# Chunked recurrence: products by 32-row tiles for pairs of heads, a PSUM bank of state for each sequence, and paired VectorE operations

### Which function is being tuned?

```python
def chunk_ttt_linear(q, k, v, w, b, eta, scale=1.0):     # q, k, v: (2, 1024, 16, 32)
    B, T, H, D = q.shape
    NC = T // CHUNK                                      # CHUNK = 16: 64 chunks
    ...
    tri = jnp.tril(jnp.ones((CHUNK, CHUNK), bool))
    S0 = jnp.zeros((B, H, D, D), q.dtype)

    def step(S, inp):
        qi, ki, vi, ei = inp
        kh = jnp.einsum('bchd,bhde->bche', ki, S)
        target = vi - ki
        mu = jnp.mean(kh, -1, keepdims=True)
        rstd = jax.lax.rsqrt(jnp.var(kh, -1, keepdims=True) + EPS)
        kh_hat = (kh - mu) * rstd
        g = w * kh_hat + b - target
        gw = g * w
        v_new = (gw - jnp.mean(gw, -1, keepdims=True) - kh_hat * jnp.mean(gw * kh_hat, -1, keepdims=True)) * rstd
        A = jnp.einsum('bchd,bshd->bhcs', qi, ki)
        A = jnp.where(tri, A, 0.0) * jnp.transpose(ei, (0, 2, 1))[:, :, None, :]
        qh = jnp.einsum('bchd,bhde->bche', qi, S) - jnp.einsum('bhcs,bshe->bche', A, v_new)
        o = qi + _ln(qh, w, b)
        S = S - jnp.einsum('bchd,bche->bhde', ki * ei[..., None], v_new)
        return (S, o)
    S_fin, o = jax.lax.scan(step, S0, (qc, kc, vc, ec))
```

### Which lines change?

- `R32` takes the place of `R64`: the products of keys with queries and with the next chunk's keys are made for a pair of heads (64 feature rows, 32 token rows) in place of four heads (128 rows, 64 columns). `am`, `cross` and the mask `tri` are half as wide.
- The products of `cross` and `am` with u use 32 x 32 tiles, four to a group.
- The state has one PSUM bank for each sequence, and the state update uses 32 rows of the keys, 64 columns and 32 columns of u. `ub`, the copy of u spread over the two sequences, and its mask `seq` are gone. ScalarE copies the state out in two instructions.
- ScalarE copies the keys' product from PSUM into `pair` before it squares it. VectorE takes both sums in one reduction over twice the elements, and scales both tensors by the inverse deviation in one product. The small product `re` moves to GpSimd.

```diff
--- before.py
+++ after.py
@@ -1115,25 +1115,25 @@
     ST, NI = NCH, NT
     STEPS, HALF = ST * NI, ST // 2
     ph = Phase(nc, "ttt")
-    bS, bQ, bA, bC = bank[0:4]
-    bH = bank[4:6]
+    bS, (bQ, bA, bC), bH = bank[0:2], bank[2:5], bank[5:7]
     G = KC
-    R64 = HG * TTT
-    tri, seq = ph.sb("tri", [P, R64]), ph.sb("seq", [P, 2])
+    R64, R32, NP = HG * TTT, HG * TTT // 2, 2
+    tri = ph.sb("tri", [P, R32])
     w_row, w2 = ph.sb("w_row", [P, G, DH]), ph.sb("w2", [P, G, DH])
-    zero = ph.sb("zero", [P, 2 * P])
+    zero = ph.sb("zero", [P, P])
     KQ = ph.sb2("KQ", [P, 2, B, ST, G, R64])
     kk = ph.sb2("kk", [P, ST, G, HG, DH])
     te = ph.sb2("te", [P, ST, G, DH + 1])
     qh = ph.sb2("qh", [P, ST, G, DH])
-    S = ph.sb("S", [P, G, B, DH])
-    am, cross = ph.sb("am", [P, G, R64]), ph.sb("cross", [P, G, R64])
-    u, ub = ph.sb("u", [P, G, DH]), ph.sb("ub", [P, G, B, DH])
-    c1, c2, c3, c4, c5, c6 = (ph.sb(f"c{k}", [P, G, DH]) for k in range(6))
-    eps, m, re = ph.sb("eps", [P, 1]), ph.sb("m", [P, 6, G]), ph.sb("re", [P, G])
+    S = ph.sb("S", [P, B, G, DH])
+    am, cross = ph.sb("am", [P, G, R32]), ph.sb("cross", [P, G, R32])
+    u = ph.sb("u", [P, G, DH])
+    squares, pair, scaled = (ph.sb(n, [P, 2, G, DH]) for n in ("squares", "pair", "scaled"))
+    c1, c2, c3, c4 = (ph.sb(f"c{k}", [P, G, DH]) for k in range(4))
+    eps, m, re = ph.sb("eps", [P, 1]), ph.sb("m", [P, 5, G]), ph.sb("re", [P, G])
     s = {n: nc.alloc_semaphore(name=f"ttt_{n}") for n in (
-        "consts", "zero", "eps", "w2", "s0", "S", "KH", "KS", "QS", "A", "KK", "cross", "sq", "s2", "sd", "xw", "r1", "v1", "rs", "re",
-        "t", "hat", "gw", "p", "r2", "q", "v2", "u", "ub", "am", "SU", "AU", "qh")}
+        "consts", "zero", "eps", "w2", "s0", "S", "KH", "KS", "QS", "A", "KK", "cross", "sq", "kh", "sums", "sd", "xw", "v1", "rs", "re",
+        "t", "gw", "p", "r2", "q", "v2", "u", "am", "SU", "AU", "qh")}
     cleared, in_KQ, in_te, qh_out = ([nc.alloc_semaphore(name=f"ttt_{n}{f}") for f in range(2)] for n in ("cleared", "in_KQ", "in_te", "qh_out"))
 
     def place(n):
@@ -1153,7 +1153,7 @@
     with nc.Block() as block:
         @block.sync
         def _(sp):
-            for t, src in ((tri, K["tri"]), (seq, K["seq"]), (w_row, a["ln_w"])):
+            for t, src in ((tri, K["tri"]), (w_row, a["ln_w"])):
                 sp.dma_start(t[:] if len(t.shape) < 3 else t[:].rearrange("p g d -> p (g d)"), src).then_inc(s["consts"], 16)
 
             def load(i):
@@ -1199,6 +1199,14 @@
             nc.gpsimd.memset(zero[:], 0.0).then_inc(s["zero"], 1)
             nc.gpsimd.memset(kk[0][:], 0.0).then_inc(cleared[0], 1)
             nc.gpsimd.memset(kk[1][:], 0.0).then_inc(cleared[1], 1)
+            for n in range(STEPS):
+                f, r = place(n)
+                pool.wait_ge(s["rs"], n + 1)
+                if r == 0:
+                    pool.wait_ge(in_te[f], 16 * 16 * (n // (2 * ST) + 1))
+                if n:
+                    pool.wait_ge(s["u"], n)
+                nc.gpsimd.tensor_tensor(re[:], m[:, 3], te[f][:, r, :, DH], ALU.mult).then_inc(s["re"], 1)
 
         @block.scalar
         def _(act):
@@ -1207,10 +1215,11 @@
             def deviation(n):
                 act.wait_ge(s["KH"], n + 1)
                 if n:
-                    act.wait_ge(s["r2"], n)
-                nc.scalar.activation(c2[:].rearrange("p g e -> p (g e)"), bH[n % 2][:, 0:P], ACT.Square).then_inc(s["sq"], 1)
-                act.wait_ge(s["s2"], n + 1)
-                nc.scalar.activation(m[:, 2], m[:, 1], ACT.Sqrt, scale=1.0 / DH, bias=eps[:, 0:1]).then_inc(s["sd"], 1)
+                    act.wait_ge(s["t"], n)
+                nc.scalar.copy(pair[:, 1].rearrange("p g e -> p (g e)"), bH[n % 2][:, 0:P]).then_inc(s["kh"], 1)
+                nc.scalar.activation(squares[:, 0].rearrange("p g e -> p (g e)"), bH[n % 2][:, 0:P], ACT.Square).then_inc(s["sq"], 1)
+                act.wait_ge(s["sums"], n + 1)
+                nc.scalar.activation(m[:, 2], m[:, 0], ACT.Sqrt, scale=1.0 / DH, bias=eps[:, 0:1]).then_inc(s["sd"], 1)
 
             def state(n):
                 act.wait_ge(s["SU"], n)
@@ -1218,8 +1227,10 @@
                     act.wait_ge(s["QS"], n)
                     act.wait_ge(s["KS"], n + 1)
                 else:
-                    act.wait_ge(s["s0"], 1)
-                nc.scalar.copy(S[:].rearrange("p g b e -> p (g b e)"), bS[:, 0:2 * P]).then_inc(s["S"], 1)
+                    act.wait_ge(s["s0"], B)
+                for b in range(B):
+                    last = nc.scalar.copy(S[:, b].rearrange("p g e -> p (g e)"), bS[b][:, 0:P])
+                last.then_inc(s["S"], 1)
 
             state(0)
             act.wait_ge(s["eps"], 1)
@@ -1229,7 +1240,7 @@
                 if n + 1 < STEPS:
                     act.wait_ge(s["KK"], n + 1)
                     act.wait_ge(s["KH"], n + 1)
-                    nc.scalar.copy(cross[:].rearrange("p g n -> p (g n)"), bC[:, 0:G * R64]).then_inc(s["cross"], 1)
+                    nc.scalar.copy(cross[:].rearrange("p g n -> p (g n)"), bC[:, 0:G * R32]).then_inc(s["cross"], 1)
                     deviation(n + 1)
                     state(n + 1)
                 act.wait_ge(s["AU"], n + 1)
@@ -1240,7 +1251,7 @@
         @block.vector
         def _(dve):
             nc.vector.memset(eps[:], 1e-6).then_inc(s["eps"], 1)
-            dve.wait_ge(s["consts"], 16 * 3)
+            dve.wait_ge(s["consts"], 16 * 2)
             nc.vector.tensor_tensor(w2[:], w_row[:], w_row[:], ALU.mult).then_inc(s["w2"], 1)
             dve.wait_ge(s["w2"], 1)
 
@@ -1249,47 +1260,41 @@
 
             for n in range(STEPS):
                 f, r = place(n)
-                kh = bH[n % 2][:, 0:P].rearrange("p (g e) -> p g e", g=G)
+                dve.wait_ge(s["kh"], n + 1)
+                nc.vector.tensor_tensor(squares[:, 1], pair[:, 1], w2[:], ALU.mult).then_inc(s["xw"], 1)
+                dve.wait_ge(s["xw"], n + 1)
                 dve.wait_ge(s["sq"], n + 1)
-                nc.vector.tensor_reduce(m[:, 1], c2[:], AX, ALU.add).then_inc(s["s2"], 1)
-                nc.vector.tensor_tensor(c3[:], kh, w2[:], ALU.mult).then_inc(s["xw"], 1)
-                dve.wait_ge(s["xw"], n + 1)
-                nc.vector.tensor_reduce(m[:, 4], c3[:], AX, ALU.add).then_inc(s["r1"], 1)
-                dve.wait_ge(s["r1"], n + 1)
-                nc.vector.scalar_tensor_tensor(c4[:], over_e(m[:, 4]), -1.0 / DH, c3[:], ALU.mult, ALU.add).then_inc(s["v1"], 1)
+                nc.vector.tensor_reduce(m[:, 0:2].rearrange("p k g -> p (k g)"), squares[:].rearrange("p k g e -> p (k g) e"), AX, ALU.add).then_inc(s["sums"], 1)
+                dve.wait_ge(s["sums"], n + 1)
+                nc.vector.scalar_tensor_tensor(pair[:, 0], over_e(m[:, 1]), -1.0 / DH, squares[:, 1], ALU.mult, ALU.add).then_inc(s["v1"], 1)
                 dve.wait_ge(s["sd"], n + 1)
+                if n:
+                    dve.wait_ge(s["re"], n)
                 nc.vector.reciprocal(m[:, 3], m[:, 2]).then_inc(s["rs"], 1)
                 dve.wait_ge(s["v1"], n + 1)
                 dve.wait_ge(s["rs"], n + 1)
-                nc.vector.tensor_tensor(c3[:], c4[:], over_e(m[:, 3]), ALU.mult).then_inc(s["t"], 1)
-                nc.vector.tensor_tensor(c1[:], kh, over_e(m[:, 3]), ALU.mult).then_inc(s["hat"], 1)
+                nc.vector.tensor_tensor(scaled[:], pair[:], m[:, 3].unsqueeze(1).unsqueeze(3).to_broadcast([P, 2, G, DH]), ALU.mult).then_inc(s["t"], 1)
                 if r == 0:
                     dve.wait_ge(in_te[f], 16 * 16 * (n // (2 * ST) + 1))
                 dve.wait_ge(s["t"], n + 1)
-                nc.vector.tensor_tensor(c3[:], c3[:], te[f][:, r, :, 0:DH], ALU.add).then_inc(s["gw"], 1)
-                nc.vector.tensor_tensor(re[:], m[:, 3], te[f][:, r, :, DH], ALU.mult).then_inc(s["re"], 1)
-                dve.wait_ge(s["hat"], n + 1)
+                nc.vector.tensor_tensor(c1[:], scaled[:, 0], te[f][:, r, :, 0:DH], ALU.add).then_inc(s["gw"], 1)
                 dve.wait_ge(s["gw"], n + 1)
-                nc.vector.tensor_tensor(c2[:], c3[:], c1[:], ALU.mult).then_inc(s["p"], 1)
+                nc.vector.tensor_tensor(c2[:], c1[:], scaled[:, 1], ALU.mult).then_inc(s["p"], 1)
                 dve.wait_ge(s["p"], n + 1)
-                nc.vector.tensor_reduce(m[:, 5], c2[:], AX, ALU.add).then_inc(s["r2"], 1)
+                nc.vector.tensor_reduce(m[:, 4], c2[:], AX, ALU.add).then_inc(s["r2"], 1)
                 dve.wait_ge(s["r2"], n + 1)
-                nc.vector.tensor_tensor(c5[:], c1[:], over_e(m[:, 5]), ALU.mult).then_inc(s["q"], 1)
+                nc.vector.tensor_tensor(c3[:], scaled[:, 1], over_e(m[:, 4]), ALU.mult).then_inc(s["q"], 1)
                 dve.wait_ge(s["q"], n + 1)
-                nc.vector.scalar_tensor_tensor(c6[:], c5[:], 1.0 / DH, c3[:], ALU.mult, ALU.subtract).then_inc(s["v2"], 1)
```

(48 more changed lines are left out.)

### What did one profiled run look like?

The page is one execution under the profiler, slowest core; times in us unless marked ns, Lnnn a source line. Parts: engine busy times, 40 slices in busy tenths (PEclk is TensorE's granted clock), DMA queues, the critical chain, the costliest instruction groups (busy, mean ns, idle before and its releaser), DMA issues. The chain is left out here.

```text
span 2855.3 us, 50829 instructions
## 1 busy us (share of the span) xinstructions
PE 2284.0 (80%) x19044; PEld 1967.7 (69%) x19044; DVE 1645.0 (58%) x3546; ACT 1081.9 (38%) x2084; POOL 1033.1 (36%) x809
## 2 busy tenths in 40 slices
PE   8999993888884999844444899499999999999940
PEld 6888872667663888833322677399999899999930
DVE  4556553444442788856664664355565555666658
ACT  3222222455452333322222211255555555555523
POOL 3445440222211000012220037566666566666621
PEclk9999985988985899975656999799999999999975
DMA  2111102344446365522233200223324544234137
GB/s 100 34 34 34 34 16 107 122 155 155 151 153 215 94 164 150 108 72 88 89 110 129 87 1 1 88 93 105 136 79 166 213 136 139 75 133 139 40 149 279
DMA packets 161186, 312.27 MB, mean 109 GB/s; under 512 B 67369, under 2 KB 93737, under 8 KB 146317
## 3 DMA queue, kind: packets, MB, share of 16 engines
q1 hardware_dynamic: 112893, 190.21, 20.6%
q0 software_dynamic: 44480, 115.41, 12.0%
q10 hardware_dynamic: 3680, 4.82, 0.5%
HBM read 305.22 MB, written 110.47 MB: 146 GB/s over the span
## 5 line engine op out<-in xcount | busy, mean ns | idle before, releaser
L91 PE MATMUL bank<-routed_xh,routed_guh 128*128 128x256 f32 (+1 forms) x1536 | 438.6, 286 | 28.0 <-DVE routed_xl L2106 27.9
L92 PE MATMUL bank<-routed_xh,routed_gul 128*128 128x256 f32 (+1 forms) x1536 | 438.0, 285 | 0.0
L93 PE MATMUL bank<-routed_xl,routed_guh 128*128 128x256 f32 (+1 forms) x1536 | 435.9, 284 | 0.0
L2140 DVE TENSOR_TENSOR routed_gul<-routed_guf,routed_guh 128x2816 fp32r<-128x2816 f32 x64 | 198.0, 3093 | 250.4 <-ACT routed_guh L2083 250.4
L91 PEld LDWEIGHTS bank<-routed_xh,routed_guh 128*128 128x128 f32 (+1 forms) x1536 | 281.4, 183 | 36.4 <-issue 34.0
L2024 POOL DMA_INDIRECT routed_x<-mid_x,routed_xi x132 | 277.9, 2105 | 55.8 <-issue 53.4
L93 PEld LDWEIGHTS bank<-routed_xl,routed_guh 128*128 128x128 f32 (+1 forms) x1536 | 282.8, 184 | 0.0
L92 PEld LDWEIGHTS bank<-routed_xh,routed_gul 128*128 128x128 f32 (+1 forms) x1536 | 281.1, 183 | 2.0
L2033 POOL DMA_INDIRECT mid_y<-routed_y,routed_yi x132 | 138.8, 1052 | 246.4 <-ACT routed_y L2099 223.8
L2083 ACT CAST routed_guh<-routed_guf 128x2816 fp32r<-128x2816 f32 x64 | 163.5, 2555 | 34.4 <-DMA routed_guf<-in_GU,routed_wi 32.0
L1820 POOL DMA_INDIRECT mid_slots<-moe_pair,moe_slot x96 | 99.4, 1035 | 206.3 <-DVE moe_slot L1747 177.3
(11 more groups left out here) (458 smaller groups left out, 6058.6 us busy)
## 6 DMA issues: line engine op xcount, KB each, us to landing
last_y<-mid_y SPq DMA_DIRECT2D x16, 1536.0 KB, 9.7
mid_ks<-ffn_kT SPq DMA_DIRECT2D x16, 1024.0 KB
mid_qs<-ffn_qT SPq DMA_DIRECT2D x16, 1024.0 KB
ttt_KQ<-mid_ks SPq DMA_DIRECT2D x16, 1024.0 KB, 7.3
ttt_KQ<-mid_qs SPq DMA_DIRECT2D x16, 1024.0 KB, 12.4
mid_te<-ffn_te SPq DMA_DIRECT2D x16, 264.0 KB
ttt_te<-mid_te SPq DMA_DIRECT2D x64, 66.0 KB, 5.4
gla_xT<-in_xT SPq DMA_DIRECT2D x16, 256.0 KB, 3.1
```

The costliest lines, as they stand in the source:

```text
L91: pe.matmul(out, hi(c), whi(c), start=start and c == 0, stop=False, skip_group_check=True)
L92: pe.matmul(out, lo(c), whi(c), start=False, stop=False, skip_group_check=True)
L93: last = pe.matmul(out, hi(c), wlo(c), start=False, stop=stop and c == n - 1, skip_group_check=True)
L2140: nc.vector.tensor_tensor(gul[q][:].rearrange("p a c n -> p (a c n)"), guf[q][:], guh[q][:].bitcast(F32).rearrange("p a c n -> p (a c n)") ...
```

### How fast was the old version?

| | |
|---|---|
| median of 3 runs | 2864.91 us (2851.86 to 2879.87) |
| profiled execution, its own time | 2857.09 us |
| its span | 2855.3 us |
| TensorE busy | 2284.0 us (80%), 19044 matmuls |
| VectorE busy | 1645.0 us (58%), 3546 instructions |
| ScalarE busy | 1081.9 us (38%), 2084 instructions |
| GpSimd busy | 1033.1 us (36%) |
| mean granted clock of TensorE | 0.870 |
| first to last `ttt_u` (L1285) | 918.4 to 1245.3 us |

### What was predicted before the run?

It took TensorE's record issue to bound every step: 160 records at 4.3 to 4.8 us plus 1.08 us, taken as 5.55 us. At 0.36 us x 64, 23 us more than 2864.9 gave 2888 us, 8 in 10 between 2850 and 2930.

### Did it help?

Slower: a run takes 1.4% more time than it did.

The kernel after takes 2914.48 us (median of 10 runs, 2900.99 to 2921.19) against 2876.23 us before (10 runs, 2851.86 to 2886.27, with the three of the table before among them): a ratio of 1.0141, 95% interval [1.0111, 1.0171], 38 us slower. Each ratio is taken to runs of before made beside it: their median is 2876.23 us here, 2861.26 us for the first four experiments and 2868.25 us for the last two. The profiled execution has a span of 2908.9 us.

The account below looks back on a forecast made before the run.

Parts of the forecast that it names:

- VectorE pairing: In the recurrence chain, two pairs of operations become two wide ones: 0 to 0.1 us gained a step.
- the chain from the cross products to u: L1347 matmuls, ScalarE's square, a dozen dependent VectorE operations, then u: one of two things closing a step; 4.8 us.
- TensorE's own queue: TensorE's matmuls in each step: the other thing closing a step, bounding it always after the change, at 5.4 to 5.9 us.
- some 19 steps of before without a wait for u: In a stretch of about 59 steps TensorE waits for u in 40; in the other 19 it is itself the last.
- 27 to 30 ns of issue whatever its size: Price of each small TensorE matmul record, if issue sets it: 160 records take 4.3 to 4.8 us a step.
- The 160 records: Matmul records a step of L1347, L1358, L1316 and L1352 after the change, up from 72: 4.3 to 4.8 us.
- The two matmul groups with the state: TensorE's stretch from L1302 to the idle time: takes 1.08 us a step and stays.
- the 5.55 us forecast: Step time taken for the 64 recurrence steps, from a range of 5.4 to 5.9 us, bound by TensorE.

Follow-up runs that it names:

- the first four experiments: Kernel after with: only the pairing, 1.0068; pairing plus 32-row state update, 1.0068; full-array state update back, 1.0218; most key and query load data left out, 1.0069.
- the last two: Kernel before with 88 added matmul records of zeros a step, 1.0232; kernel after with the ScalarE and VectorE chain of before, 1.0165.

### Why the time was forecast and the reason was not

The main cause of the measured 1.0141 [1.0111, 1.0171] is that TensorE runs out of instructions. The 32-row tiles raise its matmul records from 104 to 192 a step, each with a weight load beside it, and its instructions arrive in packets of 16,384 bytes that in no stretch of these traces start closer than 3.25 us, and up to 7.7 us apart while the keys and queries of a later block are loaded. In the stretch from 935 to 1235 us TensorE sat idle for 44.2 us put down to issue, against 3.3 us before; scaled to the stage of 394 us that is 58 us. Each of the 36 gaps of this stretch ends 1.2 to 1.8 us after a packet of instructions has finished. A step without a gap takes 5.04 us, the mean step 6.25 us: (6.25 - 5.04) x 63 = 76 us. Of these, 58 are listed as idle time. Another 0.2 to 0.3 us of each gap is hidden under the record before it, whose end the profile models (a gap listed with 0.57 us made its step 0.86 us longer), which over some 46 gaps is about 12 us; the few us left are pauses too short to be listed. The step without a gap is shorter than the mean step of before (5.19 us), by 9 us over the stage, so without the gaps the change would by this sum have gained a little. The stage is 66.9 us longer in the two profiled executions, the whole 53.6 us, and the medians differ by 38 us.

Three runs carry this. The kernel after with most of the bytes of the key and query loads taken away, at the same granted clock of 0.50, lost the gaps of 2 to 3 us, kept those of up to 1 us (19.5 us in all), shortened the stage from 393.8 to 363.0 us and came to 1.0069 [1.0034, 1.0104]. The 32-row products without the VectorE pairing gave 46.2 us of gaps and 1.0165 [1.0106, 1.0225]. Before's kernel with 88 records of zeros added to each step, and nothing else of the change, showed 27.0 us of such gaps in the same stretch. It took 1.0232 [1.0168, 1.0297] of before's time, but more than half of that is the lower clock: 21 of its 62 steps were granted 0.50 in some or all of their time, and they hold 83 of the 101 us that its steps lie above the 5.08 us of one without a gap, with only 24 of the 83 listed as gaps.

Point by point:

- The prediction said that the chain from the cross products to u and TensorE's own queue both close a step, and that with 192 records TensorE would be the last in all of them. That held: the waits of TensorE for u fell from 24.9 to 0.3 us. It forecast 23 us more, 2888 us, and 38 us more were measured, 2914.5 us, within its range of 2850 to 2930. It took TensorE's queue for the bound in the some 19 steps of before without a wait for u, but not the reason. In the trace 15 of them are steps of 5.70 us in place of 4.88 us, with the granted clock at 0.50 for part of the time: (5.70 - 4.88) x 15 / 63 = 0.2 us of the mean step of 5.19 us. One of them runs from 1010.19 to 1015.89 us; the products of keys in it, L1316, take 1.97 us in place of 1.15, and the granted clock from 1013 to 1015 us was 0.50:

```profile
1010.19 0.66 PE L1347 MATMUL bank<-ttt_u,ttt_cross 64*64 64x32 f32 x16 [0.61 <-DVE ttt_u L1285]
...
1012.57 1.97 PE L1316 MATMUL bank<-ttt_KQ 128*64 128x64 f32 x32
...
1015.89 0.66 PE L1347 MATMUL bank<-ttt_u,ttt_cross 64*64 64x32 f32 x16
```

- The step that failed is the price of a small record: "27 to 30 ns of issue whatever its size", read as a floor from groups that took 27 to 37 ns a record. It wasn't a floor. On four 32 x 32 tiles in turn, records of zeros added to the kernel before took 0.88 us / 88 = 10 ns each at a granted clock of 1.00; after the change the records of cross products, output product and keys took 16 to 18 ns at 0.50. The 160 records that were put at 4.3 to 4.8 us took 0.58 + 1.00 + 0.58 + 1.01 = 3.2 us. The two matmul groups with the state were held to stay at 1.08 us and took 1.86 us (1011.62 to 1013.48) at a granted clock of 0.50; at that clock they took 1.80 us before the change too (924.42 to 926.22). The sum of the step without gaps, 5.04 us, is 0.5 us below the 5.55 us forecast; the gaps, not in the forecast at all, put 1.2 us on top. Two errors of opposite sign met, and it is luck that the time came out near.
- Before's rows had the sign that the 27 to 37 ns were not a floor of issue. Until 935 us the granted clock was low, a mean of 0.52 from 905 us and 0.50 from 922 to 926 us. There the 32 records of L1316, the products of keys, took 924.42 - 922.66 = 1.76 us, 55 ns each, against 31 ns at 1.00:

```profile
922.66 1.97 PE L1316 MATMUL bank<-ttt_KQ 128*64 128x64 f32 x32
924.42 1.01 PE L1302 MATMUL bank<-ttt_S,ttt_KQ 128*64 128x32 f32 x16
...
926.22 1.07 PE L1347 MATMUL bank<-ttt_u,ttt_cross 64*64 64x32 f32 x16
```

  A cost that goes from 31 to 55 ns when the granted clock goes from 1.00 to 0.50 is no fixed price of a record, and smaller tiles brought it down, to 16 ns for the same products at 0.50. Record by record the trace of before says it too: at 1.00 the starts of L1316 stand 6 to 7 and 51 to 52 ns apart in turn. Records that go over four tiles in turn start 10 ns apart on average in the run with the added records.
- The clock was left out of the sum. It was 0.91 in this stretch before and 0.50 in all of it after, and 0.50 too in the two runs that kept the small products of keys and of u but changed the state update or the pairing. Alone it costs little here: TensorE's groups at 0.50 sum to 5.04 us, and the chain through VectorE takes 4.95 us (4.61 us from the cross products to u and 0.34 us from there to the next cross products, as from 1000.10 to 1000.44 us in the trace of before; with the VectorE pairing alone the steps at 1.00 took 4.95 us), so a faster clock could have taken some 0.1 us off a step. With the state update put back to full-array matmuls the same clock did cost: that group took 1.89 us in place of 1.03 us, the step without gaps 5.93 us, and the kernel 1.0218 [1.0180, 1.0256].
- The VectorE pairing was put at 0 to 0.1 us gained a step. It lost. From the start of the cross products to the start of u the chain takes 1007.15 - 1002.54 = 4.61 us after and 1004.97 - 1000.44 = 4.53 us before. The rows of the kernel after show why:

```profile
1004.95 0.45 DVE L1276 TENSOR_TENSOR ttt_scaled<-ttt_pair,ttt_m 128x256 f32<-128x256 f32 x1
...
1005.43 0.29 DVE L1280 TENSOR_TENSOR ttt_c<-ttt_scaled,ttt_te 128x128 f32<-128x128 f32 x1
```

  The product with two halves takes 0.45 us, and the next operation, which uses only one of them, starts behind the whole (1005.43, 0.48 us after 1004.95). Before, the two products started 0.21 us apart and the next one 0.20 us behind the second, 0.41 us in all:

```profile
1002.77 0.29 DVE L1264 TENSOR_TENSOR ttt_c<-ttt_c,ttt_m 128x128 f32<-128x128 f32 x1
1002.98 0.28 DVE L1265 TENSOR_TENSOR ttt_c<-bank,ttt_m 128x128 f32<-128x128 f32 x1
...
1003.18 0.28 DVE L1269 TENSOR_TENSOR ttt_c<-ttt_c,ttt_te 128x128 f32<-128x128 f32 x1
```

  With the pairing alone the kernel took 1.0068 [1.0040, 1.0097] of before's time, some 18 us more, of which the longer chain explains 5 us; the rest stays open. In the kernel after it costs nothing that can be told, since without it the ratio was 1.0165 [1.0106, 1.0225]: TensorE is late there, and the chain has room.

What stays open is where the fetch of instructions loses its time. That data loads lengthen it is shown (packets up to 7.7 us apart, and at most 4.87 us with most of the loaded data left out); why packets keep 3.25 us apart is not: between the two that stand closest, at 1007.08 and 1010.33 us, the other DMA traffic was 3 GB/s, a DMA share of 0.01. Nor is it shown why these small products are granted 0.50 throughout. The medians are 38 us apart and the profiled executions 53.6 us because the profiled one of before was among its shorter ones: 2857.1 us, 19 us under the median. The kernel before takes longer where it is granted less: over 21 executions, from 2850.9 us at a mean clock of 0.872 over the program to 2885.0 us at 0.857.

### What carries over to other kernels?

Count the instructions of an unrolled stage against time as well as the work: here 2 x 192 TensorE instructions in 5 us, about 1.5 packets of 16,384 bytes a step, were more than the packets, at least 3.25 us apart, brought, and idle time put down to issue in the middle of a group, at a position that moves evenly through the stream, is the sign. Before you call the lowest cost of a small matmul a floor, look at the same group at the other clock: what grows when the granted clock falls, as from 31 ns at 1.00 to 55 ns at 0.50 here, is no fixed price, and smaller tiles brought it down to 16 ns. And when a run is to show what a cause costs, read its granted clock too: the added records of zeros brought the gaps, but the lower clock made more than half of that run's loss. Two operations made into one of twice the width gained nothing here, where the pair already overlapped and the next one needed only the first: it started 0.48 us behind the start of the wide one, and 0.41 us behind the first of the two before.

### What did the runs show of the hardware that was not expected?

- Matmul records over four small tiles in turn start 10 ns apart on average at a granted clock of 1.00 (88 records of 32 x 32 in 0.88 us) and 16 to 18 ns apart at 0.50 (64 in 1.01 us, 32 in 0.58 us).
- With 32-row tiles for the products of keys and of u, the clock that TensorE was granted was 0.50 in the whole stage; the 64-row form of the same products had 0.91 from 935 to 1235 us in the profiled run of before and 0.67 in that of the pairing alone.
- Instructions come in packets of 16,384 bytes, never closer than 3.25 us in these traces; 11,156 more instructions were 44 more packets, and while the large data loads ran (205 to 430 GB/s over an interval between packets) the packets stood 6 to 7.7 us apart, against at most 4.87 us with most of that data left out.
- A TensorE that had run out of instructions went on 1.2 to 1.8 us after a packet had finished, in all 36 gaps of the stretch.
